# First and second attention of a two-layer audio tower: instruction sequences reordered on five engines, and four value products summed by fp32 identity matmuls in PSUM

### What is the reference?

```python
def act_quant(x):                     # int8 grid: by head in the attention, by token elsewhere
    scale = 127.0 / clip(max(abs(x), -1), EPS)
    return clip(round(x * scale), -128, 127) / scale
def bit_linear(x, W):                 # ternary weights: round(W / s) in {-1, 0, 1}
    s = clip(mean(abs(W)), EPS)
    return x @ (clip(round(W / s), -1, 1) * s).T

h = patches @ tok_W.T + b             # 64 sequences of T = 4 positions, C = 512: 256 tokens
# layer 0: attention over the 4 positions, 16 heads of 32
x = act_quant(layernorm(h)); q, k, v = (act_quant(heads(bit_linear(x, W))) for W in (Wq, Wk, Wv))
w = act_quant(softmax(q @ k.T / sqrt(32)))
h = h + act_quant(bit_linear(act_quant(w @ v), Wp))
# layer 0: top 2 of 16 experts (all 16 are computed), silu(gate) * up, down
h = h + moe(layernorm(h))
# layer 1: causal attention, 16 query heads, 4 key/value heads; then the Hadamard FFN (512 -> 2048 -> 512)
h = h + causal_attention(layernorm(h)) @ Wo
h = h + hadamard_ffn(layernorm(h))
```

### Which lines change?

On ScalarE, the second weight sum runs before the first sign masks, the copies of the expert remainders move behind the first softmax, the copies of the second attention's output matrix move into the last two expert pairs, and two one-column activations (`spare1`) are put in with the function of a later one. On TensorE, bf16 matmuls of ones (`early_warm`) are put into the first stage, and the second tile's transposes of the second attention move between two groups of its products. On VectorE, `weight_scale` and the value path move up and the first key product moves behind it. GpSimd's second low part waits for the sum over folded key products (`qk_done` 3). The four value products of each tile are no longer added by two VectorE additions: four fp32 matmuls with the identity add them in PSUM bank 3 or 7, and VectorE reads the sum there. Not shown below: `o1_hi` now lies over the raw first matrix of the second attention (`l1_raw`, free once `w1_ready` is at 4) and `o1_lo` in place over the raw output matrix, `spare1` has one column, and `o1_ready` counts to 2.

```diff
@@ -406,6 +412,8 @@
             pool.wait_ge(k16_ready, TILES)
             for e in range(2):
                 pool.wait_ge(guh_ready, e + 1)
+                if e == 1:
+                    pool.wait_ge(qk_done, 3)
                 pool.tensor_tensor(B["gu_lo"][e][:], main_of(e), B["gu_hi"][e][:].bitcast(F32), ALU.subtract
                                    ).then_inc(gu_ready, 1)
             pool.wait_ge(rw_hi_ready, 1)
...
@@ -473,18 +481,16 @@
             act.wait_ge(bias_done, 1)
             act.copy(bias[:], bank[7][:]).then_inc(bias_ready, 1)
             abs_sum(0)
-            for n in range(2):
-                side(0, n)
             abs_sum(1)
-            for n in range(2):
-                side(1, n)
+            for m in range(2):
+                for n in range(2):
+                    side(m, n)
             act.wait_ge(qx_ready, 2)
             for n in range(2):
                 side(2, n)
             main_high(0)
             main_high(1)
             abs_sum(3)
-            rest_high(0)
             act.wait_ge(g_ready, 3)
             act.copy(A["gx"][:, :, :, 0, :], A["g3"][:, 1:3]).then_inc(gx_ready, 1)
             act.wait_ge(scl_done, 1)
...
@@ -492,13 +498,14 @@
                      ).then_inc(gx_ready, 1)
             for n in range(2):
                 side(3, n)
-            rest_high(1)
-            act.wait_ge(ld_small, 32)
-            act.copy(rw_hi[:], router_raw[:]).then_inc(rw_hi_ready, 1)
             for k in range(KC):
                 act.wait_ge(tern_done, k + 1)
                 act.copy(A["tern_p"][:, k, :], tern_bank(k)[:]).then_inc(tern_ready, 1)
             exp(0, A["sc"][:, 2], A["sc"][:, 3])
+            rest_high(0)
+            rest_high(1)
+            act.wait_ge(ld_small, 32)
+            act.copy(rw_hi[:], router_raw[:]).then_inc(rw_hi_ready, 1)
             xt_high(0)
             xt_high(1)
...
@@ -563,6 +570,10 @@
                 hidden_high(3 * p)
                 if p < 2 + KC:
                     w1_high(p - 2)
+                else:
+                    act.wait_ge(w1_ready, KC)
+                    i = p - 2 - KC
+                    act.copy(half_of(L["o_hi"], i), half_of(o1_raw, i)).then_inc(o1h_ready, 1)
                 dn_high(p)
                 gate_silu(3 * p + 1)
                 if p + 1 < PAIRS:
...
@@ -570,8 +581,7 @@
                 hidden_high(3 * p + 1)
                 gate_silu(3 * p + 2)
             hidden_high(UNITS - 1)
-            act.wait_ge(up_done, UNITS)
-            act.copy(L["o_hi"][:], o1_raw).then_inc(o1h_ready, 1)
+            act.activation(spare1[:], neg_half[:], ACT.Exp)
 
 
             xt_high(4)
...
@@ -585,16 +595,25 @@
                     act.wait_ge(fu_done, f - 1)
                 act.copy(M["w_hi"][f % 2][:], ffn_chunk_raw(f)).then_inc(fwh_ready, 1)
 
-            for t in range(TILES):
-                f_high(t)
+            def kv_out(t):
                 act.wait_ge(qkv1_done, 2 * t + 1)
                 act.copy(L["kv"][:, t, :], tb(t, 3)[:, 0:2 * KV * D]).then_inc(kv1_ready, 1)
+
+            def q_out(t):
                 act.wait_ge(qkv1_done, 2 * t + 2)
                 act.activation(L["q"][:, t, :], tb(t, 2)[:], ACT.Copy, scale=float(D) ** -0.5).then_inc(q1_ready, 1)
-            for t in range(TILES):
-                n = 2 * t + 2
-                exp(2 + t, L["sc"][:, 2, t, 0:n], L["sc"][:, 3, t, 0:n])
-                xt_high(6 + t)
+
+            kv_out(0)
+            f_high(0)
+            q_out(0)
+            kv_out(1)
+            exp(2, L["sc"][:, 2, 0, 0:2], L["sc"][:, 3, 0, 0:2])
+            q_out(1)
+            f_high(1)
+            xt_high(6)
+            exp(3, L["sc"][:, 2, 1, 0:4], L["sc"][:, 3, 1, 0:4])
+            act.activation(spare1[:], neg_half[:], ACT.Silu)
+            xt_high(7)
 
 
             xt_high(8)
...
@@ -687,9 +706,16 @@
                               had[:].unsqueeze(1).to_broadcast([P, 2, P]), start=True, stop=True)
 
 
+            def early_warm(count, spare_bank=bank[6]):
+                ones_b = onesf[:].bitcast(BF16)
+                for _ in range(count):
+                    pe.matmul(spare_bank[:, 0:TOK], ones_b[:, 0:P], ones_b[:, 0:TOK], start=True, stop=True)
+
             pe.wait_ge(con_ready, 1)
+            early_warm(5)
             pe.wait_ge(ld_bias, 16)
             pe.matmul(bank[7][:], onesf[0:1, :], bias_row[:], start=True, stop=True).then_inc(bias_done, 1)
+            early_warm(2)
             pe.wait_ge(ld_tok, 16)
             pe.wait_ge(by_pos_ready, 1)
             for t in range(TILES):
...
@@ -721,12 +747,16 @@
                     last = pe.transpose(ps[:, k * P:(k + 1) * P], A["qx"][:, t, k * P:(k + 1) * P], ident_b[:])
                 last.then_inc(qxt_done, 1)
 
+            early_warm(26)
             weight_total(0, bank[3][:, 0:1])
+            early_warm(16)
+            weight_total(1, bank[7][:, 0:1])
             pe.wait_ge(con_ready, 6)
             quantised_transposes(0)
-            weight_total(1, bank[7][:, 0:1])
+            early_warm(4)
             pe.wait_ge(qxt_ready, 1)
             project(0, 0, 0)
+            early_warm(8)
             project(0, 1, 0)
             quantised_transposes(1)
             pe.wait_ge(qxt_ready, 2)
...
@@ -741,6 +771,7 @@
                 for t in range(TILES):
                     project(2, n, t)
             weight_total(3, bank[5][:, 0:1])
+            early_warm(8, bank[1])
             pe.wait_ge(g_ready, 3)
             pe.matmul(bank[1][:, 0:2 * TILES * H], swap_f[:], A["g3"][:, 1:3].rearrange("p m a h -> p (m a h)"),
                       start=True, stop=True).then_inc(scl_done, 1)
...
@@ -751,7 +782,14 @@
                 for n in range(2):
                     last = pe.matmul(tern_bank(k)[:], ident_b[:], side_of(3, n)[:, k, :], start=(n == 0), stop=(n == 1))
                 last.then_inc(tern_done, 1)
-            warm_up(1, bank[3], WARM[0])
+            pe.wait_ge(gx_ready, 2)
+            warm_up(1, bank[1], WARM[0])
+            for t in range(TILES):
+                for c in range(2):
+                    pe.wait_ge(val0_ready, 2 * t + c + 1)
+                    for a in range(TILES):
+                        last = pe.matmul(tb(t, 3)[:], ident, prod0[:, t, 2 * a + c, :], start=(c + a == 0), stop=(c + a == 2))
+                last.then_inc(sum0_done, 1)
             pe.wait_ge(tern_ready, KC)
             for t in range(TILES):
                 transposes(t, A["xn"], t)
...
@@ -876,14 +914,15 @@
 
 
             warm_up(2, bank[3], WARM[1])
-            for t in range(TILES):
-                transposes(4 + t, L["xn"], t)
-            keep_warm(bank[3], FILL)
+            transposes(4, L["xn"], 0)
+            keep_warm(bank[3], 5)
             pe.wait_ge(w1_ready, KC)
             for t in range(TILES):
                 for dst, a, b in ((tb(t, 3)[:, 0:QKV1 - C], C, QKV1), (tb(t, 2)[:], 0, C)):
                     pe.wait_ge(xt_hi_ready, 5 + t)
                     high_products(dst, t, lambda k: w1_hi[:, k, a:b], lambda k: w1_lo[:, k, a:b])
+                    if (t, a) == (0, C):
+                        transposes(5, L["xn"], 1)
                     pe.wait_ge(xt_ready, 5 + t)
                     low_products(dst, t, lambda k: w1_hi[:, k, a:b]).then_inc(qkv1_done, 1)
                 pe.wait_ge(kv1_ready, t + 1)
...
@@ -1070,14 +1109,14 @@
             embedded(1)
             o.mark(normalised(0, 0, A["xn"]), 0)
             moments(1)
+            weight_scale(0, bank[3][:, 0:1])
             token_scale(0)
             token_round(0)
-            weight_scale(0, bank[3][:, 0:1])
+            weight_scale(1, bank[7][:, 0:1])
             o.mark(normalised(0, 1, A["xn"]), 1)
+            transposed_out(0)
             token_scale(1)
-            transposed_out(0)
             token_round(1)
-            weight_scale(1, bank[7][:, 0:1])
 
             sc, sh = A["sc"], A["sh"]
             am3, g3, f3, c3 = A["am3"], A["g3"], A["f3"], A["c3"]
...
@@ -1117,56 +1156,49 @@
                                   q16[:].unsqueeze(2).to_broadcast([P, TILES, TILES, C]), ALU.mult
                                   ).then_inc(qk_done, 1)
 
-            largest(0, 0)
             transposed_out(1)
             dve.wait_ge(ld_att[2], 16)
             dve.tensor_reduce(A["asum"][:, 2:3], big_raw[:, 2 * KC * C:3 * KC * C], AX, ALU.add, apply_absolute_value=True
                               ).then_inc(abs2_done, 1)
+            largest(0, 0)
+            weight_scale(2, bank[3][:, 0:1])
             largest(0, 1)
-            weight_scale(2, bank[3][:, 0:1])
             head_scales(0)
             head_round(0, q16_ready)
             largest(1, 0)
             largest(1, 1)
             head_scales(1)
             head_round(1, k16_ready)
+            largest(2, 0)
+            largest(2, 1)
+            weight_scale(3, bank[5][:, 0:1])
+            head_scales(2)
+            head_round(2, v16_ready)
+
```

(96 more changed lines are left out.)

### What does the profiler show before the change?

How to read it: one execution, slowest core, us unless ns; L and a number is a source line. 1 busy time by engine, 2 the same in 40 slices (tenths; PEclk the granted TensorE clock), 3 DMA queues, 4 the chain that set the end, 5 groups by cost and what they waited for, 6 DMA issues and landing times. The chain is left out here.

```text
span 314.4 us, 4542 instructions
## 1 busy us (share of the span) xinstructions
PE 264.0 (84%) x1730; PEld 231.0 (73%) x1731; DVE 243.4 (77%) x441; ACT 144.2 (46%) x233; POOL 15.7 (5%) x32
## 2 busy tenths in 40 slices
PE   7158313686998999999999998969999999999993
PEld 2124100675997989999999997857899998999862
DVE  2919996889569799989988786868746896787683
ACT  2585563000474466556564333421127765475540
POOL 0300700001000000000000003100000000000000
PEclk9999857697999999999999999996999999999999
DMA  6930159980312573563530029067000000000002
GB/s 254 415 141 0 34 161 379 444 352 0 135 68 96 207 298 121 211 255 120 202 101 3 0 67 429 40 238 298 0 0 2 0 3 2 0 0 3 0 2 67
DMA packets 6567, 40.47 MB, mean 129 GB/s; under 512 B 1169, under 2 KB 1425, under 8 KB 5266
## 3 DMA queue, kind: packets, MB, share of 16 engines
q1 hardware_dynamic: 6546, 40.18, 33.5%
HBM read 39.13 MB, written 0.52 MB: 126 GB/s over the span
## 5 line engine op out<-in xcount | busy, mean ns | idle before, releaser
L832 PE MATMUL bank<-s_xt_hi,s_gu_hi 128*128 128x256 f32 x120 | 33.6, 280 | 0.0
L833 PE MATMUL bank<-s_xt_lo,s_gu_hi 128*128 128x256 f32 x120 | 33.5, 279 | 0.0
L834 PE MATMUL bank<-s_xt_hi,s_gu_lo 128*128 128x256 f32 x120 | 33.5, 279 | 0.0
L945 PE MATMUL bank<-s_xf_hi,s_f_hi 128*128 128x256 f32 x128 | 31.4, 284 | 0.1
L945 PE MATMUL bank<-s_xf_hi,s_f_lo 128*128 128x256 f32 x128 | 31.2, 282 | 0.0
L457 ACT CAST s_xt_hi<-bank 128x512 fp32r<-128x512 f32 x10 | 5.9, 587 | 49.2 <-PE bank L653 39.2
L686 PE MATMUL bank<-s_had 128*128 128x256 f32 x141 | 21.9, 312 | 7.8 <-DVEq L1209 7.8
L686 PEld LDWEIGHTS bank<-s_had 128*128 128x128 f32 x141 | 20.4, 217 | 9.0 <-DVEq L1209 8.7
L945 PEld LDWEIGHTS bank<-s_xf_hi,s_f_hi 128*128 128x128 f32 x128 | 24.1, 188 | 0.7 <-ACT s_xf_hi L604 0.3
L945 PEld LDWEIGHTS bank<-s_xf_hi,s_f_lo 128*128 128x128 f32 x128 | 24.1, 189 | 0.4
L1449 DVE TENSOR_TENSOR s_f_lo<-s_ffn_raw,s_f_hi 128x1024 fp32r<-128x1024 f32 x16 | 19.6, 1223 | 5.5 <-ACT s_f_hi L586 5.5
(11 more groups left out here) (247 smaller groups left out, 707.3 us busy)
## 6 DMA issues: line engine op xcount, KB each, us to landing
s_moe_raw<-moe_gu SPq DMA_DIRECT2D x16, 768.0 KB, 5.9
s_ffn_raw<-ffn_w SPq DMA_DIRECT2D x4, 2048.0 KB, 11.1
s_moe_raw<-moe_dn SPq DMA_DIRECT2D x8, 768.0 KB, 4.3
s_big_raw<-att_w SPq DMA_DIRECT2D x4, 1024.0 KB, 8.4
s_big_raw<-down_w SPq DMA_DIRECT2D x1, 4096.0 KB, 25.7
s_l_raw<-l_w SPq DMA_DIRECT2D x1, 2560.0 KB, 15.2
out<-s_h SPq DMA_DIRECT2D x4, 128.0 KB, 2.3
s_tok_w<-tok_w SPq DMA_DIRECT2D x1, 256.0 KB, 2.8
```

Source lines behind the costliest of these rows:

```text
L832: pe.matmul(dst, w_hi, xt_hi[:, k, :], start=(k == 0), stop=False)
L833: pe.matmul(dst, w_hi, xt_lo[:, k, :], start=False, stop=False)
L834: last = pe.matmul(dst, w_lo, xt_hi[:, k, :], start=False, stop=(k == KC - 1))
L945: pe.matmul(tb(j, n)[:, 0:TOK], M[w][j][:, k, n * P:(n + 1) * P], M["xf_hi"][:, k, :], start=(w == "w_hi" and k == 0), stop=False)
```

### What were the times without the change?

| | us |
|---|---|
| median of 3 runs (lowest to highest) | 317.85 (316.34 to 318.35) |
| the profiled execution's own time | 316.2 |
| its span in the profile | 314.4 |

### What was expected?

Chains of short instructions across engines, not a full engine, bound both attentions; 9.8 + 1 + 4.5 = 15.3 us, less about 1.5 us in new waits, takes 317.85 to 304 us, range 299 to 311.

### Faster or slower?

Run time went down by 4.2%.

The median is 304.4 us (303.51 to 305.13, four runs) against 318.09 us before: the ratio is 0.958, with a 95% interval of 0.9531 to 0.9628. The profiled execution took 305.13 us, with a span of 303.3 us in the profile.

A forecast was written before the change was run, and what follows sets the result against it.

The forecast's parts named there:

- the sum came to: Whole kernel: gains of 9.8, 1 and 4.5 us, 15.3 us together, with about 1.5 us lost in new waits.
- a step on the experts: Experts between the two attentions: should only move earlier, the output matrix's halves being no longer than earlier pairs' copies.
- The estimate of 5.7 us: First attention: with both weight sums ahead of the masks, value masks start at about 21.5 us, not 27.18: 5.7 us.
- The key product and the copies: First attention: key product clear of GpSimd, 2.2 us; exponential no longer waiting behind copies, its argument ready 1.9 us before.
- all three: First attention: weight sum order, key product and copies ahead of the exponential, together 9.8 us.
- The value sums in PSUM: First attention: additions leave VectorE; eight fp32 matmuls cost about 7.6 us, half hidden; net gain about 1 us.
- The second attention: Subtraction, table load and query copy leave the path, first products start earlier: 4.5 us.
- new waits: Whole kernel: about 1.5 us of the 15.3 us gain will be lost in them.
- The way to the slower side: First attention: early matmuls delay weight totals some 4 us, sums at 1.2 GHz cost 15 us; about 322 us.

### Why was the prediction right, and where it was wrong?

The prediction said 304 us, and 304.4 us was measured. Its mechanism held in the two attentions, but that the total is so close is partly luck: of the 13.8 us that the sum came to, the two traces show 11.1 us, since a step on the experts failed, and the medians differ by 2.6 us more for a reason that no trace shows.

**The main cause** is the order of the work in the first attention. That chains of short instructions and no full engine bound this stage was said. It holds for the stage (VectorE, the busiest, 60.73 of 82 us) but not for all of it: from 31 to 45 us VectorE was busy 13.19 of 14.00 us, and there it is the order on VectorE that counts. ScalarE made two sign masks before the second weight sum, and the value masks, two stages on, started at 27.18 us. The rows show what lies between, first of the kernel before, then of the changed one:

```profile
18.90 0.58 PE L705 MATMUL bank<-s_asum,s_onesf 128*128 128x1 f32 x2 [5.48 <-ACTq L440]
19.35 3.57 PE L711 MATMUL bank<-s_side,s_qxt 128*128 128x512 bf16 x8
...
23.90 2.28 DVE L1123 TENSOR_REDUCE s_asum<-s_big_raw 128x1 f32<-128x2048 f32 x1
```

```profile
15.74 1.04 PE L737 MATMUL bank<-s_side,s_qxt 128*128 128x512 bf16 x4 [0.19 <-DVE s_qxt L1104]
...
19.12 2.28 DVE L1161 TENSOR_REDUCE s_asum<-s_big_raw 128x1 f32<-128x2048 f32 x1
```

In TensorE's sequence the total of the second sum stood ahead of the first projections, so these waited for ScalarE, and VectorE's weight sum for the value masks came behind them. With both sums first the projections start 3.6 us earlier and the value masks start at 22.41 us. With this order alone put back, the exponential of the softmax went from 42.02 to 47.47 us and the time rose by 5.1 us. The estimate of 5.7 us for it was a little high: the masks start 4.8 us earlier.

**The key product and the copies** were put at 2.2 and 1.9 us. They are right in kind and size, and one edit brought both. The key product beside GpSimd takes 3.40 us, alone 1.22 us, and with the product put back ahead of the values and GpSimd not held back, the last weight scale was late too, which made the exponential wait 2.0 us behind the copies of the ternary matrix. Together that run was 4.5 us slower. The copies of the expert remainders, which the change also moves, were put back in no run; that they were on the path is not shown. The Trainium skill, on the page "SBUF — State Buffer", section "Who interferes with whom", says that VectorE and GpSimd share a pair of ports, held by one instruction at a time. The trace agrees: the product, which starts 0.02 us behind a subtraction of GpSimd, got 2.18 us longer, and one such subtraction takes 2.35 us. For all three the sum was 9.8 us; the exponential came 8.43 us earlier.

**The value sums in PSUM** were put at 1 us net, with eight fp32 matmuls at 7.6 us. The matmuls took 7.13 us, at a granted clock of 1.00 (2.4 GHz), and the stretch from the exponential to the first expert matmul shrank by 1.45 us; with VectorE adding again it was 1.9 us longer. So this second half of the change is worth about a seventh of the whole. The prediction set VectorE's additions against the time of the matmuls. A term that it left out goes the same way: from the exponential to the experts the mean granted clock was 0.94 with the sums on TensorE and 0.77 with VectorE adding, and the matmuls ahead of the first transposes took 4.13 us there instead of 2.39. Which of the two gives how much of the 1.9 us is not shown.

**The second attention** was put at 4.5 us; the stretch to the first FFN matmul shrank by 4.69 us. The exponential comes 13.67 us after the expert output and not 17.65: the first products no longer wait for the other tile's transposes, and the table load stands at the end of the expert stage, behind ScalarE's last copy there. With this whole part put back the exponential came 17.66 us after the expert output again. Its steps were not put back one by one, so how they share the 4.0 us is not shown. The other 0.7 us lie behind the exponential, where the mean granted clock was 0.87 in the kernel before and 1.00 in the changed one; whether the clock gave them is not shown.

**The failed step** is that the experts "should only move earlier", and that the halves of the output matrix are no longer than the copies that earlier expert pairs carried; I allowed 1.5 us for new waits in all. The second is also a wrong reading: VectorE's subtraction for a half takes 1.22 us, for one of the earlier pieces 0.95 us. The expert stage got 3.69 us longer, in three parts that the runs tell apart:

- 1.3 us at its start, because TensorE's clock fell there. The rows are the table by stretch (the third number from the end is the granted clock), of the kernel before, of the changed kernel and of the run without the matmuls of ones, each from some 2 us before the first expert matmul:

```profile
80.00:86.00 6.00, 6.00 (x54) 6.00 (x54) 3.20 (x12) 2.54 (x4) 0.00 (x0) 1.00 0.40 146
```

```profile
70.00:76.00 6.00, 6.00 (x41) 6.00 (x41) 2.14 (x6) 1.33 (x2) 0.00 (x0) 0.72 0.41 143
```

```profile
70.00:76.00 6.00, 6.00 (x53) 6.00 (x54) 2.99 (x11) 2.46 (x4) 0.00 (x0) 1.00 0.38 130
```

  TensorE is busy throughout in all three, but in the changed kernel it ran 41 matmuls and not 53 or 54, part of the time at 1.2 GHz. It had idled 3.1 us some 7 us before the experts, but so it had in the kernel before. Where the fall did not come, in the run without the matmuls of ones, the stage took 110.97 us instead of 112.28. The fall came in the same place with the order of the weight sums, the key product's place or VectorE's additions put back (0.73, 0.77 and 0.72 over 6 us), and not with the second attention put back or the new tile taken out (1.00). What sets it off stays open.
- 1.1 us in the last pair, where the subtraction for the output matrix stands in a chain of VectorE work without a gap: 9.89 us from one weighting of hidden values to the next, and 8.75 us with the subtraction put back behind the experts. This pair already carries two pieces of the folding of the FFN's last matrix, where the pair ahead of it carries one; the first half, a pair earlier, cost 0.12 us.
- 1.05 us spread over the stage, because the new one-column tile (`spare1`) moved every tile behind it in the layout (no trace shows by how much), and loads of the gate and up weights, which were moved, take 192 ns instead of 188. With the tile taken out, 1.03 us of it came back.

The rest of the 3.69 us is 0.3 us more of the tile, ahead of the first weighting (12.62 us without it and 12.94 us with it, both without the fall), less about 0.1 us behind the last pair. The traces do not say where the 2.6 us lie by which the medians differ more than the two profiled executions.

**The way to the slower side** (the matmuls of ones holding back the weight totals, the sums at 1.2 GHz) didn't come about. The first total came at 11.89 us, but ScalarE was in the second sum until 11.88 us; without these matmuls the first total came at 9.61 us and the time was the same. The sums took 7.13 us and not 15.

### What carries over to other kernels?

In a stage where no engine is full, look for the engine whose next work has its input ready but stands behind work that nobody waits for yet, and move that work back; here the sums ahead of the masks and the key product behind the value path, with the waits for copies that went with them, gave 8.4 of the 9.9 us of the first attention. Work moved into a "full" stage is nearly free only where the engine that it lands on has a gap in that very iteration: the same 1.22 us cost 0.12 us in one pair and 1.1 us in the next, so look at the last iteration by itself. When work moves off or onto TensorE, look at its granted clock before and after as well. A new small tile in the middle of the layout moves everything behind it; here a tile that was already dead served instead.

### What did the runs show of the hardware that was not expected?

One small tile changed the rate of fp32r weight loads that lie behind it in the layout. With it, a load of 128x128 gate or up weights took 191 to 192 ns and matmuls of 256 columns followed each other at 0.120 us, in the changed kernel and in all five runs that kept the tile; without it, in the kernel before and in the run that used a dead tile, it was 188 ns and 0.117 us. The moving operand lies ahead of the tile, and the program's order was the same. The down weights of the experts and the weights of the FFN lie behind the tile too, and showed no change (loads of 188 ns for the down weights; a spacing of 0.119 us in the FFN, before and after). So the address is not all of it. VectorE's and ScalarE's tiles behind it moved as well, and whether it is the weights' own address that counts was not tried.

Sixty-nine additional matmuls, 10.5 us of TensorE's time by the timeline, changed nothing that can be measured, although the first projections behind them took 0.26 us each (four in 1.04 us) instead of 0.45 us without them (eight in 3.60 us). The value masks started at 22.41 us with them and at 22.66 us without, both times released by VectorE.

The granted clock of the tables does not show the level at the start of a program. In the kernel before the first eight projections took 3.57 us (19.35 us, shown above). The rows are the next group of eight and eight matmuls of the same shape later; then the granted clock (the third number from the end) of the stretches around the first and the last group:

```profile
24.04 1.90 PE L711 MATMUL bank<-s_side,s_qxt 128*128 128x512 bf16 x8 [0.69 <-DVE s_qxt L1065]
...
46.36 3.57 PE L752 MATMUL bank<-s_side,s_ident_b 128*128 128x512 bf16 x8 [5.72 <-ACT s_side L447]
...
19.30:23.00 3.70, 3.70 (x12) 1.49 (x13) 0.42 (x4) 3.03 (x2) 0.00 (x0) 1.00 0.00 0
...
46.30:50.00 3.70, 3.57 (x8) 1.02 (x8) 2.13 (x5) 2.45 (x7) 0.32 (x1) 0.50 1.01 410
```

The first group takes as long as the last, which ran at a granted 0.50, although its own stretch reads 1.00. So that the embedding's matmuls ran at 1.2 GHz, which the price of the value sums rests on, is read from their time (3.78 us for two, against 7.13 us for eight later) and not from the granted clock, which reads 1.00 there too.
